# Score products in four quarters of 32 rows, value products step by step, and another order of the start, in a fused attention and feed-forward layer

**Profile.** One profiled execution on the slowest core, in us unless ns is written; L12 is line 12 of the kernel. 1 busy time (PEld: TensorE's weight loads), 2 busy tenths in 40 slices (PEclk: granted clock), 3 DMA queues, 4 the chain that ended last, 5 costly groups with the idle time before them and its releaser, 6 DMA issues. The chain is left out here.

```text
span 1991.3 us, 34823 instructions
## 1 busy us (share of the span) xinstructions
PE 1893.4 (95%) x11476; PEld 763.4 (38%) x11476; DVE 1596.9 (80%) x4117; ACT 1381.4 (69%) x2996; POOL 650.4 (33%) x1245
## 2 busy tenths in 40 slices
PE   7899999999999999999999999999999999999971
PEld 5222434434434444444434444443433343333321
DVE  3788888888998888888898888888898889986132
ACT  3133777677777776777777777777777777777881
POOL 6311131221334343522233443332233323321364
PEclk9677999999999999999999999999999999999995
DMA  7670141514333352422433352242414141310121
GB/s 230 191 92 15 59 119 56 133 42 101 70 91 100 97 131 74 97 99 83 95 82 91 108 119 76 76 108 71 115 51 98 64 98 45 85 51 18 57 75 39
DMA packets 167396, 174.33 MB, mean 88 GB/s; under 512 B 26224, under 2 KB 134256, under 8 KB 167216
## 3 DMA queue, kind: packets, MB, share of 16 engines
q1 hardware_dynamic: 166400, 171.52, 32.9%
q10 hardware_dynamic: 816, 0.59, 0.1%
HBM read 103.61 MB, written 68.42 MB: 86 GB/s over the span
## 5 line engine op out<-in xcount | busy, mean ns | idle before, releaser
L907 ACT ACTIVATE probs<-banks 128x512 f32<-128x512 f32 (+3 forms) x2560 | 1168.6, 548 | 470.9 <-PE banks L842 466.1
L978 DVE TENSOR_REDUCE max_part<-banks 128x1 f32<-128x512 f32 x1536 | 999.9, 683 | 133.8 <-PE banks L797 131.5
L797 PE MATMUL banks<-k_stack,q_stack 96*128 96x512 bf16 (+3 forms) x2560 | 831.3, 360 | 17.4 <-DVE max_part L978 6.9
L842 PE MATMUL banks<-q_stack,k_stack 99*128 99x512 bf16 (+3 forms) x2560 | 819.3, 351 | 15.6 <-ACT probs L907 10.1
L858 PE MATMUL banks<-probs,v_group 128*32 128x512 f32 (+3 forms) x5120 | 536.0, 536 | 4.0 <-POOL probs L671 4.0
L981 DVE CUSTOM_DVE_ANT_0 masked_tile<-banks,causal 128x128 f32<-128x128 f32 (+3 forms) x1024 | 481.0, 482 | 71.2 <-PE banks L797 69.1
L671 POOL TENSOR_SCALAR_AFFINE_SELECT probs<-probs 128x512 f32<-128x512 f32 x256 | 163.6, 640 | 844.7 <-ACT probs L907 768.9
L842 PEld LDWEIGHTS banks<-q_stack,k_stack 99*128 99x128 bf16 x2560 | 243.1, 97 | 406.5 <-ACT probs L907 209.8
L797 PEld LDWEIGHTS banks<-k_stack,q_stack 96*128 96x128 bf16 x2560 | 241.1, 98 | 396.9 <-issue 127.3
L858 PEld LDWEIGHTS banks<-probs,v_group 128*32 128x32 f32 x5120 | 133.4, 109 | 265.1 <-issue 193.3
L784 PE MATMUL banks<-xT,wT 128*128 128x512 f32 x256 | 127.8, 599 | 0.0
(11 more groups left out here) (88 smaller groups left out, 842.5 us busy)
## 6 DMA issues: line engine op xcount, KB each, us to landing
q_stack<-q_parts SPq DMA_DIRECT2D x384, 64.0 KB, 3.1
k_stack<-k_parts SPq DMA_DIRECT2D x384, 64.0 KB, 3.2
v_scratch<-v_pad SPq DMA_DIRECT2D x32, 512.0 KB, 3.1
v_group<-v_scratch SPq DMA_DIRECT2D x16, 1024.0 KB, 6.6
y_scratch<-o_sb SPq DMA_DIRECT2D x64, 256.0 KB, 2.9
q_parts<-parts SPq DMA_DIRECT2D x32, 384.0 KB, 3.5
k_parts<-parts SPq DMA_DIRECT2D x32, 384.0 KB, 2.4
x_in<-in_L_attn_x SPq DMA_DIRECT2D x18, 512.0 KB, 4.9
```

Source lines behind the costliest of these rows:

```text
L797: last = nc.tensor.matmul(ps[:, 0:cols], q_stack[:KS, a % 2, c, h, i * P:(i + 1) * P], k_stack[:KS, a % 2, kc, h, 0:cols], start=True, sto ...
L842: nc.tensor.matmul(st_ps[t % PS_RING][:, 0:w], k_stack[:, g % 2, j // TPC, h, (j % TPC) * P:(j % TPC + 1) * P], q_stack[:, g % 2, c, h, of ...
L907: nc.scalar.activation(probs[:, s % PSLOTS, h, 0:w], st_ps[t % PS_RING][:, 0:w], ACT.Exp, scale=SCALE).then_inc(exps_done, 1)
L978: last = nc.vector.reduce_max(slot, ps, AX_X)
```

**Starting point.**

| | before |
|---|---|
| time, median of 3 | 1995.41 us |
| profiled execution: its time, and the span of the trace | 1993.04 us, 1991.3 us |
| mean granted TensorE clock | 0.966 |
| TensorE products busy | 1893.4 us (95%), 11476 records |
| TensorE weight loads busy | 763.4 us (38%), 11476 records |
| VectorE, ScalarE, GpSimd busy | 1596.9, 1381.4, 650.4 us |
| first product of the maxima (L797), first exponential (L907) | at 55.80 us, at 109.58 us |

**Task.**

```python
def _layernorm(x, axis=-1, eps=1e-05):
    m = jnp.mean(x, axis=axis, keepdims=True)
    v = jnp.var(x, axis=axis, keepdims=True)
    return (x - m) / jnp.sqrt(v + eps)
...
        B, T, C, H = (4, 512, 256, 16)
        HD = C // H
        Bx, Tx, Cx = x.shape
        ...
        q = heads(x @ Wq.T + bq)
        k = heads(x @ Wk.T + bk)
        v = heads(x @ Wv.T + bv)
        scale = 1.0 / jnp.sqrt(jnp.asarray(Cx, x.dtype))
        att = jnp.einsum('bhqd,bhkd->bhqk', q, k) * scale
        mask = jnp.tril(jnp.ones((Tx, Tx), dtype=bool))
        att = jnp.where(mask, att, jnp.asarray(-jnp.inf, att.dtype))
        att = jax.nn.softmax(att, axis=-1)
        y = jnp.einsum('bhqk,bhkd->bhqd', att, v)
        y = y.transpose(0, 2, 1, 3).reshape(Bx, Tx, Cx)
        return y @ Wo.T + bo
...
            amax = jnp.max(jnp.abs(x2d), axis=-1, keepdims=True)
            x_scale = jnp.maximum(amax, EPS) / 127.0
            x_q = jnp.clip(jnp.round(x2d / x_scale), -128, 127).astype(jnp.int8)
            acc = jax.lax.dot_general(x_q, weight_q, (((1,), (1,)), ((), ())), preferred_element_type=jnp.int32)
            return acc.astype(jnp.float32) * x_scale * weight_scale[None, :]
...
    x = _layernorm(x + attn(x))
    x = _layernorm(x + ffn(x))          # x is (4, 2048, 256)
```

**Change tried.**

- Every score product, for the maxima and for the exponentials, is issued as four products with 32 weight columns each, that write 32 rows of the output bank each. Only the last of the four signals.
- The value products of a step are issued alone, no longer two steps together, and the planner's allowance of 190 ns for each pair is gone (10 ns a step).
- At the start the weights are waited for one by one, and the transposes of the output and feed-forward weights (kind "w") become pieces of the plan. The q and k units are handled in the order 0, 2, 1, 3, so that the two which the first two head groups need come first, and the stacks of groups 0 and 1 wait for those two units alone. For the first two blocks VectorE instead of GpSimd subtracts the first bf16 part. The values of a group are loaded in four pieces, and group 0's maxima go out and in over ScalarE's DMA queue.
- The planner places the products of the maxima of a group later by 18 steps of its own scale, and those of group 0 on the same rule.

```diff
@@ -201,27 +204,31 @@
 
 def plan_projection(n, places):
 
-    p = dict(zip((("xT", 0), ("xT", 1), ("qk", 0), ("qk", 1), ("qk", 2), ("qk", 3), ("v", 0), ("v", 1)), places))
+    pieces = [("xT", 0), ("xT", 1)] + [("qk", u) for u in UNITS] + [("v", 0), ("v", 1)]
+    p = dict(zip(pieces, places))
     if n >= 2:
-        on_sp(p["xT", 0] - 9, 5120, ("load_x", n), [("xT", n - 2, 1)])
+        on_sp(p["xT", 0] - 9, 2560, ("load_x", n), [("xT", n - 2, 1)])
     for i in range(CC):
         needs = [("load_x", n)] if n >= 2 else []
         needs += [("v", n - 2, 1, 1)] if n >= 2 else []
         on_pe(p["xT", i], 440, ("xT", n, i), needs, ("xT", n, i))
         on_act(p["xT", i] - 2, CH, ("copy_xT", n, i), [("xT", n, i)], ("xT", n, i))
-    for u in range(2 * CC):
-        k = 2 * CC * n + u
+    for u in UNITS:
+        k = 2 * CC * n + UNITS.index(u)
         place = p["qk", u]
         for i in range(CC):
             on_pe(place + 0.3 * i, 870, ("qk", n, u, i), [("copy_xT", n, i)], ("qk", n, u) if i == 0 else None)
-        needs = [("qk", n, u, 1)] + ([("part2", *divmod(k - 2, 2 * CC))] if k >= 2 else [])
+        needs = [("qk", n, u, 1)] + ([("part2", (k - 2) // (2 * CC), UNITS[(k - 2) % (2 * CC)])] if k >= 2 else [])
         on_dve(place - 1, 560, ("evict_qk", n, u), needs, ("qk", n, u))
         needs = [("evict_qk", n, u)] + ([("store_parts", n - 1, u)] if n else [])
         on_act(place + 1.5, CH, ("part0", n, u), needs)
-        on_pool(place + 1.5, 1160, ("rest", n, u), [("part0", n, u)])
+        if n < 2:
+            on_dve(place - 1, 560, ("rest", n, u), [("part0", n, u)])
+        else:
+            on_pool(place + 1.5, 1160, ("rest", n, u), [("part0", n, u)])
         on_act(place + 2.5, CH, ("part1", n, u), [("rest", n, u)])
         on_pool(place + 3, 1160, ("part2", n, u), [("part1", n, u)])
-        on_sp(place + 4, 1920, ("store_parts", n, u), [("part2", n, u)])
+        on_sp(place + (4 if n >= NC else 1), 1920, ("store_parts", n, u), [("part2", n, u)])
     for w in range(2):
         place = p["v", w]
         for t in range(2):
...
@@ -281,8 +288,11 @@
 
 
 
-for n in range(NC):
-    plan_projection(n, [-FRONT + 5 * n + 0.6 * k for k in range(8)])
+for n, (start, values) in enumerate(((-30, -25), (-24.5, -20), (-19, -13), (-12, -4))):
+    plan_projection(n, [start + 0.6 * k for k in range(6)] + [values, values + 0.6])
+for m, place in ((3, -12.0), (4, -11.0)):
+    on_pe(place, 450, ("w", m), [], ("w", m))
+    on_act(place - 2, CH, ("copy_w", m), [("w", m)], ("w", m))
 for n in range(NC, BLOCKS):
     b, j = n // NC - 1, n % NC
     plan_projection(n, [NSTEP * G * b + 1 + (8 * j + k) * 3.7 for k in range(8)])
...
@@ -294,13 +304,13 @@
     plan_final(m, NSTEP * (GROUPS - 1) + start)
 
 
+LATE = 18
+work = np.cumsum([150 + (CH if kc < c else (i + 1) * P) for c, h, i, kc in MAXT])
+base = np.cumsum([0] + [width(s % NSTEP)[1] + 60 for s in range(2 * NSTEP)])
 for g in range(GROUPS):
-    if g:
-        work = np.cumsum([150 + (CH if kc < c else (i + 1) * P) for c, h, i, kc in MAXT])
-        base = np.cumsum([0] + [width(s)[1] + 60 for s in range(NSTEP)])
-        places = NSTEP * (g - 1) + np.interp(work / work[-1], base / base[-1], range(NSTEP + 1))
-    else:
-        places = [-FRONT + 12 + 28.0 * t / NMAX for t in range(NMAX)]
+    rate = base[NSTEP]
+    end = base[NSTEP + LATE]
+    places = NSTEP * (g - 1) + np.interp(end - rate + rate * work / work[-1], base, range(2 * NSTEP + 1))
     for t, (c, h, i, kc) in enumerate(MAXT):
         cols = CH if kc < c else (i + 1) * P
         needs = [("stacks", g, c)] if t == 0 or MAXT[t - 1][0] != c else []
...
@@ -315,18 +325,23 @@
             on_pe(places[t] + 2, 60, ("rows", g, c), [("split", g, c)], ("rows", g, c))
             on_dve(places[t] + 1, 135, ("copy_rows", g, c), [("rows", g, c)] + (
                 [("rows_out", g - 1, c)] if g else []), ("rows", g, c))
-            on_sp(places[t] + 3, 300, ("rows_out", g, c), [("copy_rows", g, c)])
-            on_sp(places[t] + 4, 300, ("rows_in", g, c), [("rows_out", g, c)])
+            if g == 0:
+                PLAN.add("act", places[t], 70, 2400, ("rows_out", g, c), [("copy_rows", g, c)])
+                PLAN.add("act", places[t], 70, 2400, ("rows_in", g, c), [("rows_out", g, c)])
+            else:
+                on_sp(places[t] + 3, 300, ("rows_out", g, c), [("copy_rows", g, c)])
+                on_sp(places[t] + 4, 300, ("rows_in", g, c), [("rows_out", g, c)])
     for c in range(NC):
-        needs = [("store_parts", NC * (g // G) + c, u) for u in range(2 * CC)]
+        needs = [("store_parts", NC * (g // G) + c, u) for u in (g % G // 2, CC + g % G // 2)]
         if g >= 2:
             needs.append(("exp", g - 2, K_LAST[c], HG - 1))
-        place = -FRONT + 5 * (c + 1) + g if g < 2 else NSTEP * (g - 2) + K_LAST[c] + 1
+        place = (-30, -24, -18, -11)[c] if g == 0 else 4 + 4 * c if g == 1 else NSTEP * (g - 2) + K_LAST[c] + 1
         on_sp(place, 3900, ("stacks", g, c), needs)
-    needs = [("store_v", NC * (g // G) + c, w) for c in range(NC) for w in range(2)]
-    if g >= 2:
-        needs.append(("pv", g - 2, NSTEP - 2))
-    on_sp(-FRONT + 24 + g if g < 2 else NSTEP * (g - 1) + 2, 10000, ("load_v", g), needs)
+        needs = [("store_v", NC * (g // G) + c, w) for w in range(2)]
+        if g >= 2:
+            needs.append(("pv", g - 2, NSTEP - 1))
+        place = (-10, -4, 0, 8)[c] if g == 0 else NSTEP * (g - 1) + 6 + 6 * c
+        on_sp(place, 2600, ("load_v", g, c), needs)
 
 
 for g in range(GROUPS):
...
@@ -340,22 +355,19 @@
                 r, q = divmod(t - PS_RING, STILES)
                 needs.append(("exp", r, q // HG, q % HG))
             if place >= PSLOTS:
-                needs.append(("pv", (place - PSLOTS) // NSTEP, (place - PSLOTS) % NSTEP // 2 * 2))
+                needs.append(("pv", *divmod(place - PSLOTS, NSTEP)))
             on_pe(place + h / HG, w * 0.4167 + 3, ("st", g, s, h), needs)
             on_act(place + h / HG, w, ("exp", g, s, h), [("st", g, s, h)])
         if s in DIAG:
             on_pool(place - 1, 640, ("mask", g, s), [("exp", g, s, h) for h in range(HG)])
-        if s % 2:
-            needs = [("exp", g, s, h) for h in range(HG)] + [("mask", g, r) for r in (s - 1, s) if r in DIAG]
-            needs += [("exp", g, s - 1, HG - 1)]
-            if s == 1:
-                needs.append(("load_v", g))
-            if s - 1 in FIRST and g + c:
-                needs.append(("evict_out", *divmod(NC * g + c - 1, NC)))
-            on_pe(place + 2.4, 4 * 0.4167 * (w + width(s - 1)[1]) + 190, ("pv", g, s - 1), needs)
+        needs = [("exp", g, s, h) for h in range(HG)] + ([("mask", g, s)] if s in DIAG else [])
+        needs.append(("load_v", g, j // TPC))
+        if s in FIRST and g + c:
+            needs.append(("evict_out", *divmod(NC * g + c - 1, NC)))
+        on_pe(place + 2.4, 4 * 0.4167 * w + 10, ("pv", g, s), needs)
         if s in LAST:
             k = NC * g + c
-            on_act(place + 1, CH, ("evict_out", g, c), [("pv", g, s - 1)] + (
+            on_act(place + 1, CH, ("evict_out", g, c), [("pv", g, s)] + (
                 [("store_y", *divmod(k - 2, NC))] if k > 1 else []))
             on_sp(place + 2, 640, ("store_y", g, c), [("evict_out", g, c)])
 
...
@@ -542,28 +572,16 @@
                         sp.dma_start(stack[term * HD:(term + 1) * HD, g % 2, c], rows
                                      ).then_inc(stack_loaded[g % 2][c], 16)
 
-            def load_v(g):
+            def load_v(g, c):
                 b, part = g // G, g % G
                 if g % G == 0:
                     for w in range(2):
-                        sp.wait_ge(v_stored[w], 16 * NC * (b + 1))
+                        sp.wait_ge(v_stored[w], 16 * (NC * b + c + 1))
                 if g >= 2:
                     sp.wait_ge(pv_done, NSTEP * (g - 1))
-                sp.dma_start(v_group[g % 2][:].rearrange("p j h f -> p j (h f)"),
-                             v_scratch[b * T:(b + 1) * T, part * HG * VW:(part + 1) * HG * VW].rearrange(
-                                 "(j p) f -> p j f", p=P)).then_inc(v_loaded[g % 2], 16)
-
-            def rows_out(g, c):
-                k = NC * g + c
-                wait_taken(sp, "rows", g, c)
-                sp.dma_start(max_scratch[k:k + 1].rearrange("k s (r q) -> (k s r) q", q=P),
-                             max_rows[:, c]).then_inc(max_stored[k % 2], 16)
-
-            def rows_in(g, c):
-                k = NC * g + c
-                sp.wait_ge(max_stored[k % 2], 16 * (k // 2 + 1))
-                sp.dma_start(q_stack[KS:KM, g % 2, c].rearrange("s h q -> s (h q)"),
-                             max_scratch[k:k + 1].rearrange("k s f -> (k s) f")).then_inc(max_loaded[c], 16)
+                rows = v_scratch[b * T + c * CH:b * T + (c + 1) * CH, part * HG * VW:(part + 1) * HG * VW]
```

(88 more changed lines are left out.)

57 lines of the change are left out of this document (32 added, 25 removed).

**Estimate beforehand.** TensorE was taken as the bound in the steady part, VectorE's first-group maxima as limiting the start's gain. 1995 - 18 (net tiling) + 10 (shortest quarters) - 28 (start) = 1959 us, 8 times in 10 between 1910 and 2040 us.

**Outcome.** New time over old: 0.9774, so faster.

The changed kernel takes 1949.4 us (1948.3 to 1952.7, four executions) against 1995.4 us: a ratio of 0.9774, 95% interval 0.9757 to 0.9791, 46 us less. The profiled execution's span is 1948.3 us.

The account below looks back on a forecast made before the run.

Parts of the forecast that it names:

- The start: Front before attention: loads, projections and stores in needed order, subtraction on VectorE, earlier maxima; 25 to 30 us off, 28 summed.
- A change of tiling: Around TensorE's paired value products: near 0.2 us in and out, 320 pairs, 64 us taken away.
- The same cost paid by wide products between narrow ones: Projections, transposes and feed-forward products now between narrow products: about 230 runs, 46 us given back.
- Four quarters in the time of one: Score products: four quarters run side by side, 512 columns cost as before; the shortest, 128 columns, lose 10 us.
- The rival: TensorE's quarters: incomplete bf16 overlap or issue cost; 0.03 us for each of 5,120 products is 154 us, about 2105 us; slower: 0.28.
- The two parts simply added: Whole kernel: tiling's 18 us off and 10 us back summed with the start's 28 us off, without any interaction term.

**Why the prediction was right in its number and wrong in its terms.**

The forecast was 1959 us, 36 us of gain; 46 us were measured. **The main cause of the gain is the planner's shift of the maxima by 18 steps, which takes part of them out of the crowded time up to the last eviction of group 0**: with the shift undone and all else kept, the kernel takes 1977.2 us in place of 1949.4, 28 of the 46 us, and group 0 ends at 270.6 us in place of 217.4 (266.6 before the change). By that eviction TensorE has issued 328 products of the maxima without the shift and 325 in the kernel before, all 320 of groups 0 and 1 among them, but 260 with it, and VectorE's time on them falls from 187 us before the change to 147 us. The last group takes over 61 products at a cost of under 2 us.

- *The start, forecast at 28 us.* Too small, and this step failed in its reason as well: with the new start and the new places but the old tiling the kernel takes 1952.3 us, 43 us less. The forecast named loads, order, the moved subtraction and earlier maxima together and held that VectorE's work on the first group's maxima bounds what can be won; the shift, which moves such work away, has no term in it. The named parts bring nothing beside the old places: the first product of the maxima then starts at 41.9 us (55.8 before) and the first exponential at 87.5 us (109.6 before), but group 0 ends 4 us later than before. What the shift would bring without them is not known. Beside the reductions stands TensorE's clock: between 55.8 and 108.5 us, where VectorE let the products of the maxima through one by one, it was granted 0.60 of its full clock on average, and it has 1.00 in the same time now.
- *A change of tiling, forecast at 0.2 us for each of 320 pairs of value steps, 64 us.* The measured cost is 0.10 us in (a 256-column product, 0.11 us of streaming, was followed after 0.21 us) and 0.14 us out (1.86 us for a pair, 1.72 us for two steps without a change), so 77 us for 320 by estimate. The Trainium skill, "TensorEngine Tiling (Array Packing)", Key Properties, says that changing the tiling mode drains the engine; the trace agrees with these gaps, and they vanish where both neighbours have one tiling (0.22 and 0.86 us from start to start around a value step).
- *The same cost paid by wide products between narrow ones, forecast at 46 us.* Right in kind. A wide projection product costs 0.32 us more than its four quarters, gaps included, and with the projections, output projections and feed-forward products in quarters too the kernel takes 1899.9 us, 49 us less: slightly more than the forecast for all runs, transposes included.
- *Four quarters in the time of one, with 10 us for the shortest.* The first half is right: 0.22 us for 512 columns. The 10 us are wrong: two 128-column products as eight quarters take 0.11 us, just their streaming. The Trainium skill, "TensorEngine Tiling (Array Packing)", Instruction Overhead, gives about 60 cycles of overhead for each product; here eight follow one another at 0.014 us, 33 cycles of 2.4 GHz, so between products of different column groups it isn't seen, and the measurement decides; within one column group they are 0.055 us apart, 132 cycles, so there this kernel doesn't test it. The rival, 0.03 us for each product, fell with this, although 3.47 MB of instructions are fetched now, not 1.49 MB.
- *The two parts simply added.* This step failed too. Alone the tiling brings 24 us (1971.3 us), not the forecast 8, and the start 43; together they bring 46, not 67. What is missing sits in groups 3, 7 and 11, the last of a sequence: 109 us each, where the tiling alone has 101. There GpSimd stands 8.6 us for a late load of the output projection with the value product's mask behind it, TensorE stops 3.8 us, and its granted clock is half for 6.8 us, from within the stop to 4.1 us past its end. Holding that GpSimd work back in the plan brings the kernel to 1930.9 us, 18.5 of the missing 21 us. It takes both, the maxima's new places and the tiling: with the old places the three groups take 102.4, 100.5 and 101.5 us, with the old tiling 105.0, 105.2 and 104.4.

So it is luck that the number came out 10 us from the measured one; three errors partly cancelled: the start 15 us too small, the tiling 16 us too small, and a loss of 21 us that was not in the sum.

Still open: what of group 0's 49 us is TensorE's higher clock (0.95 on average up to its last eviction, 0.85 before) and what is VectorE's smaller share of maxima. Both change together, and no run separates them. Why the end behind the last eviction takes 62.4 us in place of 57.6 is open as well.

**What to carry to other kernels.**

A change of tiling costs the products on both sides, so give one tiling to everything that alternates: doing it for the attention alone moved the gaps to the projections, and doing it for those too was worth another 49 us. Where one stage works a whole group ahead of the next, the start has two groups of its work and the end has none. Placing it part of a group later moves work from the crowded start to the idle end; here earlier loads brought nothing beside the old places. When two parts of a change are worth 24 and 43 us alone and 46 together, compare group by group: the loss sat in three of sixteen groups, in an in-order engine that waited for a load with a short piece of critical work behind it.

**What the runs showed of the hardware.**

- bf16 products with 32 weight columns in four column groups run side by side without loss: 0.22 us for four of 512 columns, 0.055 us for four of 128, each with a weight load of its own; f32 ones too (8 records of 512 columns in 0.86 us, where two whole records took 1.06 us with the change of tiling).
- Within a stop of TensorE of 3.8 us its granted clock fell to half (1.2 GHz) and stayed there 6.8 us, 4.1 us of them past the stop. In the 6.5 us from just before the stop's end TensorE has 72 records, where it has 116 at full clock when the stop is taken away.
